# Conditioning chunks spread over other slots in a fused Mamba, LoRA and mixture-of-experts kernel

## What was changed

Rows from b = 1 on are concerned. Conditioning chunks 0 and 1 of a row go from slots 3 and 5 to slots 14 and 15 of the row before (for row 3, whose turn would fall in row 0, to slots 2 and 3 of row 1). Chunks 2 and 3 go from half jobs in slots 7 and 8 to the bank `small`, each in two parts: four of its matmuls in slot 5 or 7, ahead of the state sum, the other five in slot 6 or 8. The adapter's first product (`la`) and the loads behind it go one slot ahead (13 and 12). The experts' outputs 4 to 7 go from slots 15, 0, 1, 2 to slots 0 to 3, and the stores and loads of their rows with them.

```diff
@@ small_job, small_begun
-    if c == 9 and j < B:
-        return ("cond", j, 4)
+    if c in (6, 8, 9) and j < B:
+        return ("cond", j, {6: 2, 8: 3, 9: 4}[c])
...
+def small_begun(i):
+
+    b, c = split(i)
+    return small_job(i + 1) if b and c in (5, 7) else None
@@ half_job
-    if f and c <= 2:
-        return ("Bs", f - 1, 5 + c)
-    if f == 0 and c == 1:
-        return ("la", 3, 0)
-    if j < B and c in (3, 5, 7, 8, 9, 11):
-        return ("cond", j, {3: 0, 5: 1, 7: 2, 8: 3, 9: 5, 11: 7}[c])
-    if c == 14 and b + 3 < B:
-        return ("la", b + 3, 0)
-    if c == 15 and b < LAST:
-        return ("Bs", f, 4)
+    if f and c <= 3:
+        return ("Bs", f - 1, 4 + c)
+    if f == 0 and c in (1, 2, 3):
+        return (("la", 3, 0), ("cond", 3, 0), ("cond", 3, 1))[c - 1]
+    if j < B and c in (9, 11):
+        return ("cond", j, {9: 5, 11: 7}[c])
+    if c >= 13 and b + 3 < B:
+        return (("la", b + 3, 0), ("cond", b + 3, 0), ("cond", b + 3, 1))[c - 13]
@@ slot_tiles
-    for job in (late_job(i), small_job(i), half_job(i)):
+    for job in (late_job(i), None if i and small_begun(i - 1) else small_job(i), small_begun(i), half_job(i)):
@@ sync: loads of the conditioning's input
-                if c == 13 and b + 3 < B:
+                if c == (13 if b == 0 else 12) and b + 3 < B:
                     sp.wait_ge(*made(("cond", b + 2, 7)))
                     load_cond(b + 3)
@@ tensor
+            def cond_begin(o, j, m):
+                n = TILE_NO[("cond", j, m)]
+                pe.wait_ge(*loaded(n))
+                for k in range(PAIRS):
+                    last = mm(o, wt[:, n % W_RING, k, :], xb[:, k, :], start=(k == 0), stop=False)
+                return last
+
-            def cond_chunk(o, j, m):
+            def cond_chunk(o, j, m, first=0):
...
-                for k in range(KH):
+                for k in range(first, KH):
...
-                    cond_chunk(o[:, 0:T], b, k).then_inc(inc, 1)
+                    first = PAIRS if job in SMALL_NO and small_begun(i - 1) else 0
+                    cond_chunk(o[:, 0:T], b, k, first).then_inc(inc, 1)
...
+                if small_begun(i):
+                    job = small_begun(i)
+                    pe.wait_ge(small_ev, SMALL_NO[job])
+                    cond_begin(home(job)[:, 0:T], job[1], job[2])
                 if i:
                     sum_states(i - 1)
@@ scalar: rows of x2 in and out
-                if b >= 2 and c in (1, 2, 4):
-                    for k in {1: [0], 2: [1, 2], 4: [3]}[c]:
-                        load_x2(b - 1, k)
+                if b >= 2 and c in (1, 2, 3, 5):
+                    load_x2(b - 1, {1: 0, 2: 1, 3: 2, 5: 3}[c])
...
-                if b >= 2 and c in (0, 1, 3):
-                    for k in {0: [0], 1: [1, 2], 3: [3]}[c]:
-                        store_out(b - 2, k)
+                if b >= 2 and c in (0, 1, 2, 4):
+                    store_out(b - 2, {0: 0, 1: 1, 2: 2, 4: 3}[c])
```

## What the kernel has to compute

```python
h = x @ W.T + b + 2.0 * (x @ A[idx]) @ Bm[idx]        # "cond": conditioning with an adapter of rank 16
u, gate = split(h @ W_in.T)                            # 2 x 2048 features
u = silu(causal_conv4(u) + conv_b)
dt, Bs, Cs = rmsnorm of the three parts of u @ Wx.T
delta = softplus(dt @ Wdt.T + dt_bias)
state = exp(delta * A_) * state + (delta * u) * Bs     # scan over tokens, 16 states a feature
y = (sum over states of state * Cs + u * D) * silu(gate)
x = x + y @ W_out.T
x = x + experts(cond2(x))                              # second adapter, top-2 of 8 low-rank experts
```

## Baseline

| | before |
|---|---|
| time, median of 3 (lowest to highest) | 2444.64 us (2443.39 to 2446.38) |
| profiled execution | 2442.7 us, span 2440.9 us |
| TensorE matmuls busy | 2240.2 us (92%) |
| VectorE (DVE) busy | 2229.0 us (91%) |
| GpSimd (POOL) busy | 2116.4 us (87%) |
| ScalarE (ACT) busy | 1614.2 us (66%) |
| chain that ended last | PE 42%, POOL 22%, DVE 21%, issue 9%, ACT 6% |
| granted TensorE clock, mean | 0.962 |

### Its profile

How to read it: one execution, slowest core, us unless ns; L and a number is a source line. 1 busy time by engine, 2 the same in 40 slices (tenths; PEclk the granted TensorE clock), 3 DMA queues, 4 the chain that set the end, 5 groups by cost and what they waited for, 6 DMA issues and landing times.

```text
span 2440.9 us, 30553 instructions
## 1 busy us (share of the span) xinstructions
PE 2240.2 (92%) x10140; PEld 1900.0 (78%) x10140; DVE 2229.0 (91%) x2104; ACT 1614.2 (66%) x3763; POOL 2116.4 (87%) x1090
## 2 busy tenths in 40 slices
PE   8989999999899998999989999999989977787879
PEld 7777878888678877888868887788878765666767
DVE  1389999999999999999999999999999999998892
ACT  1467667776777667776677667776677666765550
POOL 0189889999999999999899999999899999999870
PEclk9999999999999999999989998999999998989989
DMA  7454445444454444544455433644345332632342
GB/s 227 143 202 109 139 137 172 150 138 132 125 191 154 147 139 158 165 147 139 136 168 161 148 130 118 208 159 136 117 165 161 122 108 70 202 104 96 112 139 97
DMA packets 133178, 352.15 MB, mean 144 GB/s; under 512 B 38733, under 2 KB 43341, under 8 KB 131549
## 3 DMA queue, kind: packets, MB, share of 16 engines
q1 hardware_dynamic: 110254, 298.28, 37.9%
q10 hardware_dynamic: 22768, 51.93, 6.2%
HBM read 339.14 MB, written 11.02 MB: 143 GB/s over the span
## 4 chain that ended last, share of the span: by engine, by line
PE 42%; POOL 22%; DVE 21%; issue 9%; ACT 6%; DMA 1%; ACTq 0%; SPq 0%; DVEq 0%; POOLq 0%
POOL st L1530 12%; DVE scan L1303 11%; PE late L692 8%; PE ubank L638 7%; PE ubank L611 7%; POOL st L1538 6%; PE gbank L590 3%; DVE st L1315 3%; DVE ubank L1284 2%; PE scan L611 2%; DVE scan L1313 2%; ACT L1223 2%; POOL st L1544 2%; ACT scan L1133 2%; PE gbank L655 2%
## 5 line engine op out<-in xcount | busy, mean ns | idle before, releaser
L1530 POOL TENSOR_TENSOR st<-w_sb,bc 128x1024 f32<-128x1024 f32 x512 | 1198.0, 2357 | 122.7 <-PE gbank L655 110.3
L1303 DVE TENSOR_TENSOR_SCAN scan<-scan,st 128x1024 f32<-128x1024 f32 x512 | 1167.5, 2288 | 33.9 <-ACT scan L1133 18.4
L1133 ACT ACTIVATE scan<-delta,A_sb 128x255 f32<-128x255 f32 x2048 | 846.1, 459 | 0.1
L1538 POOL TENSOR_TENSOR st<-st 128x1024 f32<-128x1024 f32 x255 | 601.1, 2357 | 20.8 <-DVE st L1315 10.8
L611 PE MATMUL ubank<-h,wt 128*128 128x256 f32 x1712 | 423.3, 404 | 93.1 <-ACT qg L1223 87.6
L638 PE MATMUL ubank<-h,wt 128*128 128x256 f32 x2048 | 471.2, 384 | 23.2 <-ACT qg L1223 23.2
L611 PEld LDWEIGHTS ubank<-h,wt 128*128 128x128 f32 x1712 | 345.2, 204 | 161.8 <-ACT qg L1223 109.2
L638 PEld LDWEIGHTS ubank<-h,wt 128*128 128x128 f32 x2048 | 393.6, 193 | 81.7 <-ACT qg L1223 27.2
L1315 DVE TENSOR_TENSOR st<-scan,bc 128x1024 f32<-128x1024 f32 x384 | 453.8, 1208 | 0.0
L692 PE MATMUL late<-yg,wt 128*128 128x256 f32 x1792 | 407.1, 386 | 26.3 <-DVE x L1340 22.1
L1130 ACT ACTIVATE scan<-iota 128x4 f32<-128x4 f32 x512 | 86.9, 170 | 491.7 <-DVE st L1315 455.9
(11 more groups left out here) (219 smaller groups left out, 2257.1 us busy)
## 6 DMA issues: line engine op xcount, KB each, us to landing
wt<-in_W_in SPq DMA_DIRECT2D x256, 512.0 KB, 3.6
wt<-in_W_out SPq DMA_DIRECT2D x132, 512.0 KB, 3.4
wt<-in_cond_W SPq DMA_DIRECT2D x64, 512.0 KB, 3.6
bc<-bc_rows ACTq DMA_DIRECT2D x64, 512.0 KB, 6.8
wt<-G_tiles SPq DMA_DIRECT2D x32, 512.0 KB, 3.6
wt<-in_ffn_B SPq DMA_DIRECT2D x20, 512.0 KB, 3.6
xb<-in_x SPq DMA_DIRECT2D x8, 1024.0 KB, 7.1
x<-in_x ACTq DMA_DIRECT2D x28, 256.0 KB, 4.0
```

Source lines behind the costliest of these rows:

```text
L1133: last = fn(t[:, k, 1:T], delta[:, c, 1:T], ACT.Exp, scale=A_sb[:, col:col + 1])
L1303: v_.tensor_tensor_scan(Tps[q % 2][:, :], Tps[q % 2][:, :], x_, 0.0, ALU.mult, ALU.add).then_inc(scan_done, 1)
L1530: tt(st[:, n % ST_RING, :, :], w_sb[:, i % 2:i % 2 + 1, :].to_broadcast([P, NQ, T]), bc[:, 0, q * NQ:(q + 1) * NQ, :], ALU.mult).then_inc( ...
L1538: tt(st[:, n % ST_RING, :, :], st[:, n % ST_RING, :, :], st[:, (n - 1) % ST_RING, :, :], ALU.add).then_inc(add_done, 1)
```

## Measured

Change in run time: -0.29%.

| | before | after |
|---|---|---|
| time, median (lowest to highest) | 2445.27 us (2440.45 to 2446.38), 7 runs | 2437.21 us (2436.49 to 2439.39), 7 runs |
| ratio to before | | 0.9971, 95% interval 0.9960 to 0.9983 |
| span of the profiled execution | 2440.9 us | 2436.6 us |
| TensorE, VectorE, GpSimd busy | 2240.2, 2229.0, 2116.4 us | 2248.4, 2228.7, 2117.4 us |
| chain that ended last | PE 42%, POOL 22%, DVE 21% | PE 32%, DVE 27%, POOL 19% |

A forecast was written before the change was run, and what follows sets the result against it. VectorE was taken to bound the kernel where the change acts. From 2444.6 us, 7.3 us of y_sum waits were taken off and 1.5 us added for batch 1, giving 2438.8 us, range 2435.0 to 2444.5.

The forecast's parts named there:

- The main cause: Slots 3 and 8, batches 2 to 5: VectorE's y_sum stops waiting for conditioning chunks in its bank half, giving back 7.3 us.
- Row 1: Batch 1: y_sum waits about 0.1 us in slot 2, about 2.6 in slot 3; slot 8's 0.9 goes; 1.5 us longer.
- The step that failed: Slots 13 to 15: TensorE's 5.24 us idle before slot 14's projections should absorb the chunk's 3.9 us.
- The term that was too small: Batches 2 to 5: y_sum's waits for chunks, 8.5 us less batch 1's 1.2, give back 7.3 us.
- The way to slower: Slot 12's tiles queue behind earlier loads; TensorE stalls some 3 us in four batches, 2451 us; slower by over 0.2%: 0.10.

## Review

### Why the prediction was right, and where it missed

The direction and the time were right: 2438.8 us was predicted, in a range of 2435.0 to 2444.5, and 2437.21 us measured, 8.1 us under before where 5.8 were forecast. The kernel is faster because VectorE, the busiest engine in rows 1 to 5, no longer waits for conditioning chunks at the end of slots 3 and 8 of rows 2 to 5; that the size came out so near is in part luck, as is told below.

**The main cause held.** VectorE is the engine that bounds rows 1 to 5 (98% busy in a batch before, 99% after), and what the change saves is its waiting in `y_sum`, the product and sum at a slot's end, for the last matmuls that TensorE must end ahead of it. In rows 2 to 5 eight such waits, 7.3 us, are gone, and these rows are 7.75 us shorter. With chunks 2 and 3 alone put back as half jobs, five waits of 0.82 to 0.89 us in slot 8 returned and five rows were 4.8 us longer, the kernel 2442.8 us. The Trainium skill, Perfetto Trace Analysis, section "Identifying the Most-Contended Engine", takes the engine with the highest occupancy as the one to look at, and its section "Optimization Strategy" has the gaps on that engine followed to the semaphore behind them. The traces agree for the batch: of the 6.9 us that rows 1 to 5 are shorter, 5.4 are idle time of VectorE (22.6 us before, 17.2 after), while GpSimd's waits grew from 47.3 to 56.1 us, with chunks 2 and 3 put back, and held up no scan.

**What counts is the work that stands ahead of `y_sum`.** In this kernel `y_sum` waits for the half job, the chunk in the second half of the bank in which it works itself. The Trainium skill (PSUM — Partial Sum Buffer, section "Terms") says that TensorE's writing and VectorE's reading or writing in the same bank and the same 32 partitions at once is an error; no run here shows it. But moving chunks 2 and 3 whole into another bank, ahead of the state sum, gave nothing: `y_sum` then waited 4.8 us for the state sum behind them, and the scans 2.6 us for GpSimd, and the kernel took 2443.18 us. Of the two places in the other bank that were tried, only the split into four and five matmuls over two slots shortened what stands ahead of `y_sum`; a whole chunk there but behind the sum was not tried. The prediction named nine matmuls against four or five and so was right on this, for slot 8 and for slot 3, where an expert's output of four stands in place of nine.

**Row 1.** The prediction said that slot 2's new chunk would hold `y_sum` by 0.1 us and slot 3's wait would grow from 0.27 to about 2.6, for 1.5 us in all. Measured were 0.27, 2.18 and 0.9 us. The mechanism was right; the sum was too large by 0.6 us. Slot 3's wait was 0.4 us shorter than forecast; 0.33 us went because VectorE's adding of an expert's output (0.41 us) leaves the row's last slot and comes back in slot 4 of the next; slot 8 gave back 0.1 us more; and slot 2 cost 0.2 us more than forecast.

**The step that failed.** "Slots 13 to 15 should absorb their new work", argued from TensorE's idle 5.24 us ahead of slot 14's projections against 3.9 us for the chunk. That idle time lies behind the state sum, and the sum has got a new condition: with the adapter's product in slot 13, it waits in slot 14 for ScalarE to empty the half, 1.8 us. In rows 3 and 4 TensorE's clock, 1.00 in slot 14 of row 2, was at its lower level (0.50, 1.2 GHz) when the sum and the chunk ran after that wait, the chunk took 5.5 to 5.6 us in place of 3.6, and `y_sum` waited 0.60 and 0.55 us. These two slots are 1.3 us longer. The lower clock could be seen before the change: behind those 5.24 us the projection took 5.82 us, and the same work in slot 2 of row 1 took 3.69.

The same two slots waited in a second trace of the same kernel. Four traces have this slot with the adapter's product in the same place, two of the changed kernel and one each with chunks 2 and 3 put back as half jobs and with them whole in the other bank: 16 slots 14 in rows 1 to 4. `y_sum` waited there seven times (0.51 to 0.67 us), and these are the seven in which the sum took 2.04 or 2.05 us and the chunk 5.49 to 5.64 us, both at the lower level. In the nine others one or both ran at least in part at 1.00 (the chunk took 3.62 to 5.30 us), and `y_sum` did not wait. So the sum's new wait alone holds up nothing, and the lower clock is needed with it. Whether the clock alone would do was not tried, as no kernel has the chunk in slot 14 and the adapter's product elsewhere.

**The size of the gain.** 5.8 us were forecast; the five rows gave 6.9 and 6.8 us in two traces, the medians 8.1 and 6.5. The term that was too small is that of rows 2 to 5: 7.3 forecast, 7.75 measured in spite of the 1.3 us of slot 14. The eight slots whose waits went are 8.0 us shorter, a little more than the waits. Three other slots, each with a short wait or pause before, and a cast in slot 11 are 1.2 us shorter, which was not forecast. Rows 6 and 7, which were to stay as they are, lost 1.7 us: 0.33 for the moved adding of an expert's output, 0.65 in slot 11 of row 6, where a cast on VectorE took 1.42 us in place of 0.77, 0.33 in slot 14 of row 6, where a scan waits 0.56 us for GpSimd in place of 0.23, and 0.35 in slot 9 of row 7, where VectorE waits 2.96 us for the tail's matmuls in place of 2.61. The second trace has the same four within 0.05 us; what stretches the last three was not tried. From row 1 on the traces so give 5.1 us, and that this is near 5.8 is luck in part: 1.3 us lost in slot 14 and 1.7 in rows 6 and 7 stand against some 2.5 us that were not forecast as gain. Of the 8.1, 1.4 us are that the first seven runs of before had a median so much over that of 24.

**The way to slower** was stalls by the earlier loads in slot 12. It did not come: TensorE waits for a tile once in rows 1 to 5, 0.2 us, for the `gate` tile of slot 6, not for one of slot 12. A stall by tiles existed elsewhere: with only the split of chunks 2 and 3 made in the kernel before, on top of a full slot 5, the unfinished chunk kept its place in the ring of six weight tiles, the `u` tile six places behind it came late, TensorE waited 2.8 us for it in each row, and that kernel took 2460.96 us. The full change passes that point, as its slot 5 has one tile less.

### What to carry to other kernels

Where three engines are over 90% busy, find the one whose gaps make up the time and price a change by these gaps alone; waits of the others are free as long as none shows up there. A wait for a job behind a sum or in a shared bank is shortened by making the work ahead of the waiting instruction smaller; moving the job to another buffer changes only what is waited for, if it still stands ahead. When work moves into a stretch where TensorE was idle, price it at the clock that the rows show there, not at the full one. When an accumulation is split over two stages, count which load stands a ring's length behind its weights: it can't start until the second part ends.

### What was not expected of the hardware

After 1.8 us of idle TensorE ran the same sum and chunk in 1.10 and 3.62 us in row 2 (granted clock 1.00) and in 2.04 and 5.57 us in row 3 (0.50 at first): the same idle time, the same work, and another clock. Ahead of the idle time TensorE had run the same matmuls at 1.00 in both rows; in row 3 the clock fell while it was idle, and in row 1, after 1.95 us of idle, only about 1 us after it had resumed (sum 1.15 us, chunk 5.30). And of the weight loads that come behind an unfinished chunk, one that was needed 0.9 us after its issue cost 2.8 us of TensorE's time, which with the 0.9 us is near the 3.6 us that such a tile takes from issue to landing in that kernel (median).
